# A merged cluster-and-expert stage: the root put behind the last Gelu, the experts' input normalised behind the mask, the gates divided in the final sum

## The chip, the core and the metric

The kernel runs on one core of a Trainium2 chip. The core has TensorE (PE in the profile), VectorE (DVE), ScalarE (ACT), GpSimd (POOL) and a queue for transfers (SP). The metric is the device time of one execution, in microseconds (us). Three runs of the kernel before took 1247.85, 1248.73 and 1253.55 us; the median is 1248.73. The profiled execution took 1250.29 us, of which the span from the first to the last instruction is 1248.5 us.

## The reference

A decoder of two layers on eight batches of 256 tokens, 256 wide: a causal attention, a cross attention, a quantised gated feed-forward, a second attention, and then the two blocks that the change touches. Each adds to x, and each begins with a layer norm of x.

- Clusters (the second cross attention): every one of a batch's 256 context tokens C is a cluster. For each token X: `sim = sigmoid(alpha*C.X + beta)`, the best cluster by argmax, a one-hot mask; per cluster `(sum of sim*mask*X + C) / (count + 1)`; then `X + sum over clusters of sim * that`.
- Experts (the second feed-forward): tokens of a batch are averaged, `logits = pooled @ gate_w.T + gate_b`, the two highest of 8 logits are kept, `gates = softmax` over them, every expert is `gelu(x @ w_e.T + b_e)`, and the result is the sum of `gates_e * expert_e`.

```python
sim_out = sim * one_hot(argmax(sim))
out_k = (einsum('bkt,btd->bkd', sim_out, X) + C) / (mask.sum(-1) + 1)
x = x + X + einsum('bkt,bkd->btd', sim, out_k)      # X = layernorm(x)
...
masked = where(logits < second_highest, -inf, logits)
gates = softmax(masked)
x = x + einsum('be,beso->bso', gates, gelu(einsum('bsd,eod->beso', layernorm(x), expert_w) + expert_b))
```

## The kernel before

Each engine has its own program, written by hand in its order; engines wait for each other by semaphores, and an instruction that waits holds up all that stand behind it on its engine. Five stages follow each other. The change touches the last one alone, which begins at about 1033 us.

That stage is a software pipeline over batches. Iteration n of a loop to B + 3 = 11 handles the clusters of batch n, the normalisation, pooling and routing of batch n-1, the eight experts of batch n-2, and the way out of batch n-3. The loops of the four engines have the same iterations. From n = 2 to n = 7 all four parts are there. For an iteration n the steps are:

- Clusters of n. PE multiplies tokens by clusters (`by_token`, L894). ACT takes the exponential of it (`exponential`, L1248, tile c_w). DVE finds the best cluster (`best_clusters`: c_w, c_least, c_best, c_cand, c_first, and the one-hot c_mask at L1762). PE also multiplies clusters by tokens (`by_cluster`, L904); ACT makes c_sim of it (`tangent`, L1256), POOL scales c_sim and adds c_xn to x (L2025, L2027). PE sums the tokens by cluster (`aggregate_tokens`, L915, which needs c_mask), DVE makes the new clusters (`new_clusters`, c_den and c_out, L1772 to L1778), PE spreads them (`spread`, L926), DVE adds them to x and takes mean and variance (`add_clusters`, L1786 to L1791). ACT takes the root of the variance (L1310, tile std).
- Experts' input of n-1. DVE normalises x (`normalise_wide`, L1797 to L1801, tile wide_xn), PE turns it (`turn_wide`), ACT and DVE keep it in two parts (m_hi, m_lo), DVE pools it (`pool_tokens`, L1809 to L1811), PE and DVE make the logits and their top (`route`, L947 and L1817 to L1822).
- Experts of n-2. PE multiplies expert e (`expert`, L540, twelve matmuls each) into one of three banks, ACT takes the Gelu (`hidden_units`, L1282, tile hidden), DVE adds it to acc with its gate (`sum_experts`, L1844 and L1847). `weigh` (L1827 to L1833) makes the gates. A bank is free again once its Gelu has run; a slot of hidden is free once its sum has run.
- Way out of n-3. PE turns acc back (`back`, L976), DVE adds it to x (`finish`, L1854, tile y), SP sends it out.

PE's `turn` (L885) of the next batch writes the bank that `back` used, and so waits for `finish`.

ACT holds one table of functions at a time. Exp and Tanh come from one, Gelu from another, Sqrt from a third; a change of table is an instruction of its own, ACT_TABLE_LOAD, which the compiler puts ahead of the function that needs it.

## Time and profile before

| | |
|---|---|
| three runs, us | 1247.85, 1248.73, 1253.55 |
| profiled execution, us | 1250.29 |
| its span, us | 1248.5 |
| PE busy | 1059.8 us, 85% of the span |
| DVE busy | 906.0 us, 73% |
| ACT busy | 717.6 us, 57% |
| POOL busy | 203.3 us, 16% |
| mean granted PE clock | 0.936 of 2.4 GHz |

The busy shares are means over five different stages and say little about the last. That stage lies from about 1033 us to the end. A line of the timeline gives the start of a group of like instructions, the time until the last of them ends, engine, line, operation, the tile that is written and those that are read, shape and count; in brackets stands how long the engine was idle before, and who ended it. As instructions of an engine overlap by some tens of ns, the step from one start to the next is the time that one costs.

### The profile page before, as it was taken

What the parts mean: (1) busy time and instruction counts of PE and PEld (TensorE: products, weight loads), DVE (VectorE), ACT (ScalarE), POOL (GpSimd) and SP (SyncE); (2) the same over time, 40 slices, a digit from 0 to 9 for tenths busy, and PEclk for the clock granted to TensorE, in tenths of its full rate; (3) what the DMA queues carried; (4) which work ended last, traced back from release to release, by engine and by line L of the source; (5) the groups of instructions that cost most, each with busy time, mean ns of one, the idle gap of its engine ahead of it and who ended that gap; (6) DMA issues with size and microseconds to landing.
All of it is one profiled execution on the core that took longest, in us unless ns stands there. A gap on an engine that the chain in (4) does not pass through costs nothing.

```text
span 1248.5 us, 26262 instructions
## 1 busy us (share of the span) xinstructions
PE 1059.8 (85%) x9380; PEld 846.7 (68%) x9380; DVE 906.0 (73%) x2226; ACT 717.6 (57%) x1558; POOL 203.3 (16%) x353
## 2 busy tenths in 40 slices
PE   4899999999997599999779920958999985799887
PEld 4688888888885477777544410857777754588887
DVE  6778778778765478888654788347888854687875
ACT  4666567567565256656553867224665642457666
POOL 1000000000000244444100220003333312300100
PEclk9899999999999789999979975979999996899999
DMA  8000000000003000000000000010000001000000
GB/s 337 1 2 2 0 0 0 0 0 0 0 1 120 0 2 2 2 2 2 1 0 1 0 0 0 0 68 1 2 2 2 2 1 68 1 9 10 18 9 27
DMA packets 6585, 21.70 MB, mean 17 GB/s; under 512 B 1504, under 2 KB 3808, under 8 KB 5472
## 3 DMA queue, kind: packets, MB, share of 16 engines
q1 hardware_dynamic: 6496, 20.48, 4.3%
q8 instruction: 59, 0.97, 0.3%
q14 instruction: 30, 0.25, 0.1%
HBM read 18.38 MB, written 2.10 MB: 16 GB/s over the span
## 4 chain that ended last, share of the span: by engine, by line
PE 57%; DVE 20%; issue 12%; ACT 6%; DVEq 3%; DMA 1%; SPq 0%; POOL 0%; ACTq 0%; POOLq 0%
PE bank L540 25%; PE duo L731 7%; PE bank L756 5%; PE duo L621 4%; PE duo L862 4%; DVE rowmax L1431 3%; PE bank L667 2%; PE bank L788 2%; PE bank L783 2%; PE bank L549 2%; DVE p L1444 1%; PE bank L646 1%; DVE gate L1679 1%; DVE peaks L1525 1%; DVE acc L1847 1%
## 5 line engine op out<-in xcount | busy, mean ns | idle before, releaser
L1525 DVE TENSOR_REDUCE peaks<-duo 128x4 f32<-128x1024 f32 x128 | 156.4, 1222 | 54.7 <-PE duo L731 51.8
L1085 ACT ACTIVATE p<-duo,rowmax 128x128 f32<-128x128 f32 (+1 forms) x256 | 106.0, 424 | 112.1 <-DVE rowmax L1431 111.3
L1119 ACT ACTIVATE pT<-duo 128x1024 f32<-128x1024 f32 x128 | 131.3, 1026 | 36.3 <-PE duo L737 27.0
L1431 DVE TENSOR_REDUCE rowmax<-duo 128x1 f32<-128x128 f32 (+1 forms) x256 | 78.9, 350 | 44.0 <-PE duo L621 43.8
L731 PE MATMUL duo<-hi,q 32*128 32x256 f32 x512 | 80.4, 330 | 9.9 <-DVE q_shift L1543 6.6
L862 PE MATMUL duo<-downT_w,up 128*128 128x256 f32 x192 | 43.7, 392 | 51.8 <-DVE up L1708 51.8
L737 PE MATMUL duo<-q,hi 32*128 32x256 f32 x512 | 80.4, 331 | 3.1 <-ACT pT L1119 3.1
L862 PEld LDWEIGHTS duo<-downT_w,up 128*128 128x128 f32 x192 | 37.8, 198 | 58.1 <-DVE up L1708 52.7
L1960 POOL TENSOR_SCALAR q_shift<-hi,top_rows 128x256 fp32r<-128x256 f32 x64 | 58.8, 919 | 109.7 <-ACT hi L1126 109.3
L731 PEld LDWEIGHTS duo<-hi,q 32*128 32x128 f32 x512 | 48.7, 184 | 37.9 <-issue 19.9
L1444 DVE TENSOR_SCALAR p<-p,rowinv 128x128 f32<-128x128 f32 (+1 forms) x256 | 70.4, 318 | 4.6
L1126 ACT ACTIVATE hi<-bank 128x512 fp32r<-128x512 f32 x64 | 38.3, 599 | 59.4 <-PE bank L540 59.4
L756 PE MATMUL bank<-pT,v 128*32 128x256 f32 x1024 | 68.5, 385 | 0.0
L731 PE MATMUL duo<-k_ones,q_shift 32*128 32x256 f32 x512 | 67.1, 278 | 0.0
L737 PE MATMUL duo<-q_shift,k_ones 32*128 32x256 f32 x512 | 66.6, 278 | 0.0
L1627 DVE TENSOR_REDUCE peak<-gate (+2 forms) x60 | 47.0, 786 | 25.5 <-ACT gate L1184 25.5
L1188 ACT ACTIVATE expertT_w<-gate,inv 128x512 int16 (+4 forms) x44 | 43.5, 994 | 36.2 <-DVE up L1708 17.9
L667 PE MATMUL bank<-pT,v 128*64 128x256 f32 (+1 forms) x512 | 55.7, 338 | 8.2 <-DVE mix_lo L1461 7.7
L1282 ACT ACTIVATE hidden<-bank,expert_b 128x256 f32<-128x256 f32 x128 | 51.7, 476 | 17.5 <-PE bank L540 17.1
L1144 ACT ACTIVATE weighed<-bank 128x256 f32<-128x256 f32 x64 | 24.6, 384 | 64.1 <-PE bank L756 64.1
L1925 POOL TENSOR_TENSOR x<-x,bo 128x512 f32 (+1 forms) x8 | 10.5, 1314 | 303.9 <-DVE wide_xn L1331 296.2
L1847 DVE SCALAR_TENSOR_TENSOR acc<-hidden,gates,acc 128x512 f32<-128x512 f32 x56 | 42.0, 750 | 23.1 <-ACT hidden L1282 20.3
(300 smaller groups left out, 3328.0 us busy)
## 6 DMA issues: line engine op xcount, KB each, us to landing
ctxT<-in_ctxT SPq DMA_DIRECT2D x1, 2048.0 KB, 8.2
expertT_w<-in_expertT SPq DMA_DIRECT2D x1, 2048.0 KB, 8.2
out<-y SPq DMA_DIRECT2D x8, 256.0 KB, 2.1
x<-in_x SPq DMA_DIRECT2D x1, 1792.0 KB, 9.5
c_tok<-in_c_tok SPq DMA_DIRECT2D x1, 1792.0 KB, 7.9
wq<-in_wq SPq DMA_DIRECT2D x1, 1024.0 KB, 5.8
wk<-in_wk SPq DMA_DIRECT2D x1, 1024.0 KB, 7.9
wv<-in_wv SPq DMA_DIRECT2D x1, 1024.0 KB, 11.4
```

What stands on the lines that cost most here:

```text
L540: last = pe.matmul(to, stationary[i](c), moving[j](c), start=(i, j, c) == (0, 0, 0), stop=(i, j) == PARTS[-1] and c == chunks - 1)
L667: last = pe.matmul(bank[5][g * rows:(g + 1) * rows, q0:S], a.v[:, kt, i, :], a.pT[:, i % a.ring, kt * S:(kt + 1) * S - q0], start=part == ...
L731: scored = pe.matmul(duo[0][:, to], (a.q, a.q_shift)[part][r, t, at], (a.hi[:, :, 1], a.k_ones)[part][r, t, :], start=part == 0, stop=part ...
L737: turned = pe.matmul(duo[1][:, to], (a.hi[:, :, 1], a.k_ones)[part][r, t, at], (a.q, a.q_shift)[part][r, t, :], start=part == 0, stop=part ...
L756: last = pe.matmul(bank[4][i * PAD:(i + 1) * PAD, 0:S], a.v[b % 2][:, kt, 4 * m + i, :], a.pT[:, (2 * n + i // 2) % 4, (i % 2 * TT + kt) * ...
L862: last = pe.matmul(bank[u][:, tt * D:(tt + 1) * D], o_stage[u][:, m, tt * P:(tt + 1) * P], downT_w[:, m, :], start=m == 0, stop=m == FT - 1)
L1085: last = act.activation(a.p[:, h % a.p_ring, col:col + nk], bank[SCORES_IN[h]][:, col:col + nk], ACT.Exp, bias=rowmax[:, h, qt:qt + 1], ac ...
L1119: act.activation(a.pT[:, g % 4, :], duo[1][:], ACT.Exp).then_inc(s.exp, 1)
L1431: last = dve.tensor_reduce(rowmax[:, h, qt:qt + 1], bank[SCORES_IN[h]][:, col:col + nk], AX, ALU.max, negate=True)
L1444: last = dve.tensor_scalar(at, at, rowinv[:, last_h, qt:qt + 1], None, ALU.mult)
L1525: dve.tensor_reduce(a.peaks[:, g // 2 % 2, g % 2 * 2:g % 2 * 2 + 2, :].rearrange("p i q -> p (i q)"), duo[0][:].rearrange("p (q k) -> p q ...
L1960: pool.tensor_scalar(a.q_shift[:, t, :], a.hi[:, t, 0, :], top_rows[:], None, ALU.mult)
```

## The change

Four edits, all in the last stage.

- The order of the loops. PE: `turn_wide` moves from ahead of `aggregate_tokens` to behind expert 3, and `route` from ahead of `spread` to behind expert 5, which now stands between the two. ACT: `keep_wide` moves behind the Gelu of expert 3 in the same way, and the root moves from between the Gelus of experts 4 and 5 to behind that of expert 7. DVE: `best_clusters` now stands ahead of `normalise_wide`; `new_clusters` stands ahead of the sum of expert 2, and `normalise_clusters`, `pool_tokens`, sum 3, `add_clusters`, sum 4 and `route` follow in this order.
- The slots of hidden are four (KEPT) instead of three; the banks stay three (TILES).
- The gates are not divided by their sum any more; `finish` multiplies the turned sum of experts by ginv instead, in one instruction with the addition. ginv is made behind the sum of expert 1.
- The comparison with the second highest logit (in_top) is not an instruction of `route` any more, but part of the one that masks the gates in `weigh`.

```diff
 # PE
-            if 1 <= n <= B:
-                turn_wide(n - 1)
             if n < B:
                 aggregate_tokens(n)
             if n + 1 < B:
                 turn(n + 1)
             if experts_of is not None:
                 expert(n - 2, 3)
+            if 1 <= n <= B:
+                turn_wide(n - 1)
+            if experts_of is not None:
                 expert(n - 2, 4)
-            if 1 <= n <= B:
-                route(n - 1)
             if n < B:
                 spread(n)
             if experts_of is not None:
-                for e in range(5, E):
+                expert(n - 2, 5)
+            if 1 <= n <= B:
+                route(n - 1)
+            if experts_of is not None:
+                for e in range(6, E):
                     expert(n - 2, e)
 # ACT
-            if k >= TILES:
-                act.wait_ge(mo.summed, k - TILES + 1)
+            if k >= KEPT:
+                act.wait_ge(mo.summed, k - KEPT + 1)
...
-                for e in range(3, 5):
+                hidden_units(n - 2, 3)
+            if 1 <= n <= B:
+                keep_wide(n - 1)
+            if experts_of is not None:
+                for e in range(4, E):
                     hidden_units(n - 2, e)
             if n < B:
                 act.wait_ge(mo.var, n + 1)
                 act.activation(std[:, n * TT:(n + 1) * TT], moments[:, n * TT:(n + 1) * TT, 1], ACT.Sqrt,
                                bias=eps_col[:]).then_inc(mo.std, 1)
-            if experts_of is not None:
-                for e in range(5, E):
-                    hidden_units(n - 2, e)
 # DVE, weigh and finish
-            dve.tensor_tensor(gates[:, n, :], gates[:, n, :], in_top[:, n, :], ALU.mult)
+            dve.scalar_tensor_tensor(out=gates[:, n, :], in0=logits[:, n, :], scalar=top[:, n, 1:2], in1=gates[:, n, :],
+                                     op0=ALU.is_ge, op1=ALU.mult)
             dve.drain()
             dve.tensor_reduce(gsum[:, n:n + 1], gates[:, n, :], AX, ALU.add)
-            dve.drain()
-            dve.reciprocal(ginv[:, n:n + 1], gsum[:, n:n + 1])
-            dve.drain()
-            dve.tensor_scalar(gates[:, n, :], gates[:, n, :], ginv[:, n:n + 1], None, ALU.mult)
-            dve.drain()
...
+            dve.scalar_tensor_tensor(out=y[n % 2][:], in0=turn_bank[:].rearrange("p (t d) -> p t d", t=TT),
+                                     scalar=ginv[:, n:n + 1], in1=x[:, n * TT:(n + 1) * TT, :], op0=ALU.mult,
+                                     op1=ALU.add).then_inc(mo.y, 1)
```

On ACT, the end of an iteration from the Gelu of expert 4 to the next exponential; before, the root (std) stands between the Gelus and brings two table loads with it:

```order
L1282 ACTIVATE hidden<-bank,expert_b 128x256
L1310 ACT_TABLE_LOAD
L1310 ACTIVATE std<-moments,eps_col 128x2 [waits m_var]
L1282 ACT_TABLE_LOAD [waits m_summed]
L1282 ACTIVATE hidden<-bank,expert_b 128x256 [waits m_made]
L1282 ACTIVATE hidden<-bank,expert_b 128x256
L1282 ACTIVATE hidden<-bank,expert_b 128x256 [waits m_summed,m_made]
L1282 ACTIVATE hidden<-bank,expert_b 128x256
L1282 ACTIVATE hidden<-bank,expert_b 128x256 [waits m_summed,m_made]
L1282 ACTIVATE hidden<-bank,expert_b 128x256
L1248 ACT_TABLE_LOAD [waits c_mask]
L1248 ACTIVATE c_w<-duo,sim_neg 128x512 [waits c_by_token]
```

And now, from the Gelu of expert 6 on:

```order
L1285 ACTIVATE hidden<-bank,expert_b 128x256 [waits m_summed,m_made]
L1285 ACTIVATE hidden<-bank,expert_b 128x256
L1285 ACTIVATE hidden<-bank,expert_b 128x256 [waits m_summed,m_made]
L1285 ACTIVATE hidden<-bank,expert_b 128x256
L1315 ACT_TABLE_LOAD
L1315 ACTIVATE std<-moments,eps_col 128x2 [waits m_var]
L1251 ACT_TABLE_LOAD [waits c_mask]
L1251 ACTIVATE c_w<-duo,sim_neg 128x512 [waits c_by_token]
```

One of the two Gelu loads of an iteration is gone, and the load for the root stands between the last Gelu and the load for the exponential.

On DVE, from the mask to the new clusters of an iteration, before:

```order
L1762 TENSOR_SCALAR c_mask<-c_cand,c_first 128x256 x2
L1827 TENSOR_TENSOR gates<-gates,in_top 128x8
L1829 TENSOR_REDUCE gsum<-gates 128x1
L1831 RECIPROCAL ginv<-gsum 128x1
L1833 TENSOR_SCALAR gates<-gates,ginv 128x8
L1844 TENSOR_SCALAR acc<-hidden,gates 128x512
L1854 TENSOR_TENSOR y<-x,duo 128x512
L1847 SCALAR_TENSOR_TENSOR acc<-hidden,gates,acc 128x512 x2
L1772 TENSOR_SCALAR c_den<-duo 128x1
```

And now:

```order
L1764 TENSOR_SCALAR c_mask<-c_cand,c_first 128x256 x2
L1799 RECIPROCAL rstd<-std 128x2
L1333 TENSOR_SCALAR wide_xn<-x,moments,rstd 128x256 x2
L1828 SCALAR_TENSOR_TENSOR gates<-logits,top,gates 128x8
L1831 TENSOR_REDUCE gsum<-gates 128x1
L1841 TENSOR_SCALAR acc<-hidden,gates 128x512
L1851 SCALAR_TENSOR_TENSOR y<-duo,ginv,x 128x512
L1844 SCALAR_TENSOR_TENSOR acc<-hidden,gates,acc 128x512
L1868 RECIPROCAL ginv<-gsum 128x1
L1774 TENSOR_SCALAR c_den<-duo 128x1
```

The three instructions of `normalise_wide` have moved in between the mask and the gates; two small ones of the gates and one sum have left the stretch.

On PE in iteration 1, where there are no experts yet, from `aggregate_tokens` of batch 1 to `by_token` of batch 2, before (c_xm and c_mask are the operands of the aggregation, pooled_b the pooled tokens that `route` waits for, c_out the new clusters that `spread` waits for):

```order
L915 MATMUL duo<-c_xm,c_mask 128x257 x3
L549 MATMUL duo<-ident,c_xn 128x128 [waits c_xT,c_xn]
L549 MATMUL duo<-ident,c_xn 128x128 x3
L947 MATMUL duo<-routerT,pooled_b 128x8 [waits c_xT,m_pooled]
L947 MATMUL duo<-routerT,pooled_b 128x8
L926 MATMUL duo<-c_out,c_sim 128x256 [waits c_out,c_sim,c_e]
L926 MATMUL duo<-c_out,c_sim 128x256 x3
L894 MATMUL duo<-ctxT,c_xnT 128x256 [waits c_added,c_xT]
```

And now:

```order
L915 MATMUL duo<-c_xm,c_mask 128x257 x3
L549 MATMUL duo<-ident,c_xn 128x128 [waits c_xT,c_xn]
L549 MATMUL duo<-ident,c_xn 128x128 x3
L549 MATMUL bank<-ident,wide_xn 128x128 [waits m_xn]
L549 MATMUL bank<-ident,wide_xn 128x128 x3
L926 MATMUL duo<-c_out,c_sim 128x256 [waits c_out,c_sim,c_e]
L926 MATMUL duo<-c_out,c_sim 128x256 x3
L947 MATMUL duo<-routerT,pooled_b 128x8 [waits c_xT,m_pooled]
L947 MATMUL duo<-routerT,pooled_b 128x8
L894 MATMUL duo<-ctxT,c_xnT 128x256 [waits c_added,c_xT]
```

`spread` no longer stands behind `route`, and `turn_wide` stands behind the aggregation.

## Rows read from the trace of the kernel before

**Rows 1.** Windows: stretch, its length, busy PE, PEld, DVE, ACT, POOL, PEclk, DMA.

```profile
1076.00:1078.00 2.00, 2.00 (x6) 1.73 (x7) 1.34 (x6) 0.00 (x0) 0.00 (x0) 0.50 0.00 0
...
1200.00:1220.00 20.00, 16.60 (x122) 15.38 (x121) 15.56 (x41) 12.24 (x24) 1.90 (x2) 1.00 0.04 14
```

**Rows 2.** Timeline of ACT: exponentials of batches 2, 4, 7; iteration 4 between.

```profile
1083.31 0.78 ACT L1248 ACTIVATE c_w<-duo,sim_neg 128x512 f32<-128x512 f32 x1
...
1128.37 0.78 ACT L1248 ACTIVATE c_w<-duo,sim_neg 128x512 f32<-128x512 f32 x1
...
1139.92 0.84 ACT L1282 ACTIVATE hidden<-bank,expert_b 128x256 f32<-128x256 f32 x2 [0.57 <-PE bank L540]
...
1145.89 0.29 ACT L1310 ACTIVATE std<-moments,eps_col 128x2 f32<-128x2 f32 x1 [3.83 <-DVE moments L1337]
1146.21 1.28 ACT L1282 ACT_TABLE_LOAD   x1
...
1149.82 1.28 ACT L1248 ACT_TABLE_LOAD   x1
...
1196.49 0.78 ACT L1248 ACTIVATE c_w<-duo,sim_neg 128x512 f32<-128x512 f32 x1
```

**Rows 3.** Timeline of DVE in iteration 4: input normalised, mask, gates, way out.

```profile
1128.25 0.74 DVE L1331 TENSOR_SCALAR wide_xn<-x,moments,rstd 128x256 f32<-128x256 f32 x2
...
1132.22 1.97 DVE L1762 TENSOR_SCALAR c_mask<-c_cand,c_first 128x256 f32<-128x256 f32 x2
1134.12 0.15 DVE L1827 TENSOR_TENSOR gates<-gates,in_top 128x8 f32<-128x8 f32 x1
...
1135.20 0.49 DVE L1844 TENSOR_SCALAR acc<-hidden,gates 128x512 f32<-128x512 f32 x1
1135.60 0.68 DVE L1854 TENSOR_TENSOR y<-x,duo 128x512 f32<-128x512 f32 x1
1136.20 1.60 DVE L1847 SCALAR_TENSOR_TENSOR acc<-hidden,gates,acc 128x512 f32<-128x512 f32 x2
```

**Rows 4.** Timeline of POOL in iteration 4.

```profile
1132.74 1.30 POOL L2027 TENSOR_TENSOR x<-x,c_xn 128x512 f32<-128x512 f32 x1
```

**Rows 5.** Timeline of PE in iteration 4, from the aggregation to the next batch.

```profile
1134.35 1.98 PE L915 MATMUL duo<-c_xm,c_mask 128*128 128x257 f32 x8 [0.64 <-DVE c_mask L1762]
1136.43 0.63 PE L549 MATMUL duo<-ident,c_xn 128*128 128x128 f32 x4
1136.81 0.48 PE L540 MATMUL bank<-m_hi,expert_hi 128*128 128x256 f32 x2
...
1141.30 0.61 PE L947 MATMUL duo<-routerT,pooled_b 128*128 128x8 f32 x4 [1.41 <-DVE pooled_b L1811]
1141.77 1.97 PE L926 MATMUL duo<-c_out,c_sim 128*128 128x256 f32 x8
1143.39 0.58 PE L540 MATMUL bank<-m_hi,expert_hi 128*128 128x256 f32 x2
...
1147.66 1.89 PE L894 MATMUL duo<-ctxT,c_xnT 128*128 128x256 f32 x8
```

**Rows 6.** Timeline of iteration 1: PE, then DVE, then POOL.

```profile
1075.38 1.02 PE L947 MATMUL duo<-routerT,pooled_b 128*128 128x8 f32 x4 [4.37 <-DVE pooled_b L1811]
1076.25 3.51 PE L926 MATMUL duo<-c_out,c_sim 128*128 128x256 f32 x8
1080.70 1.97 PE L894 MATMUL duo<-ctxT,c_xnT 128*128 128x256 f32 x8 [0.94 <-DVE x L1786]
...
1071.47 2.27 DVE L1778 TENSOR_SCALAR c_out<-c_out,c_rden 128x256 f32<-128x256 f32 x2
...
1070.98 2.34 POOL L2034 TENSOR_TENSOR expert_lo<-expertT_w,expert_hi 128x1024 fp32r<-128x1024 f32 x1
```

**Rows 7.** Timeline of PE: `route` in iterations 7 and 8.

```profile
1209.30 0.61 PE L947 MATMUL duo<-routerT,pooled_b 128*128 128x8 f32 x4 [2.03 <-DVE pooled_b L1811]
...
1225.57 0.61 PE L947 MATMUL duo<-routerT,pooled_b 128*128 128x8 f32 x4
```

More of the change, by code:

```diff
@@ L55 @@
 ONE = 2.0 ** -40
-TILES = 3
+TILES, KEPT = 3, 4
 QMAX = 2.0 ** 15 - 1
@@ L275, in build_in @@
         m_hi, m_lo = ([sb(f"m_{part}{u}", [P, DC, S], F32R, here) for u in range(2)] for part in ("hi", "lo"))
-        hidden = sb("hidden", [P, TILES, O // P, S], F32, here)
+        hidden = sb("hidden", [P, KEPT, O // P, S], F32, here)
     wideT = sb("wideT", [P, DC, B * S])
@@ L418, in build_in @@
         pooled_b = pair("pooled_b", [P, DC, P])
-        logits, top, shifted, in_top, gates = (sb(n, [P, B, E], F32, here) for n in ("logits", "top", "shifted", "in_top", "gates"))
+        logits, top, shifted, gates = (sb(n, [P, B, E], F32, here) for n in ("logits", "top", "shifted", "gates"))
         gsum, ginv = (sb(n, [P, B], F32, here) for n in ("gsum", "ginv"))
@@ L1278, in hidden_units @@
             act.wait_ge(mo.made, k + 1)
-            if k >= TILES:
-                act.wait_ge(mo.summed, k - TILES + 1)
+            if k >= KEPT:
+                act.wait_ge(mo.summed, k - KEPT + 1)
             for oc in range(O // P):
-                last = act.activation(hidden[:, k % TILES, oc, :], tile_banks[k % TILES][:, oc * S:(oc + 1) * S], ACT.Gelu,
+                last = act.activation(hidden[:, k % KEPT, oc, :], tile_banks[k % TILES][:, oc * S:(oc + 1) * S], ACT.Gelu,
                                       bias=expert_b[:, e * (O // P) + oc:e * (O // P) + oc + 1])
@@ L1821, in route @@
             dve.tensor_scalar(shifted[:, n, :], logits[:, n, :], top[:, n, 0:1], None, ALU.subtract).then_inc(mo.shifted, 1)
[L1822 removed]
         def weigh(n):
             dve.wait_ge(mo.e, n + 1)
[L1827 removed]
+            dve.scalar_tensor_tensor(out=gates[:, n, :], in0=logits[:, n, :], scalar=top[:, n, 1:2], in1=gates[:, n, :],
+                                     op0=ALU.is_ge, op1=ALU.mult)
             dve.drain()
             dve.tensor_reduce(gsum[:, n:n + 1], gates[:, n, :], AX, ALU.add)
[L1830 to L1834 removed]
         def sum_experts(n, e):
             k = n * E + e
[L1839 removed]
+            to, frm, by = acc[n % 2][:], hidden[:, k % KEPT], gates[:, n, e:e + 1]
             dve.wait_ge(mo.hidden, k + 1)
@@ L1869, in _ @@
                 sum_experts(n - 2, 1)
-                sum_experts(n - 2, 2)
+                dve.reciprocal(ginv[:, n - 2:n - 1], gsum[:, n - 2:n - 1])
             if n < B:
                 new_clusters(n)
+            if experts_of is not None:
+                sum_experts(n - 2, 2)
+            if n + 2 < B:
+                normalise_clusters(n + 2)
             if 1 <= n <= B:
@@ L1876, in _ @@
                 sum_experts(n - 2, 3)
+            if n < B:
+                add_clusters(n)
+            if experts_of is not None:
                 sum_experts(n - 2, 4)
```

14 lines of the change are left out of this document (2 added, 12 removed).

## The prediction

> **What bounds the kernel now.** I read the page first. The change touches the last stage alone, so the busy shares of the whole span decide nothing; the row of slices shows only that PE is busier there than anything else. The second view was the windows: in the steady part of the stage PE is busy 16.6 of 20 us at a granted clock of 1.00, so it is near its limit and not at it; in iteration 1, where there are no experts yet, the clock is 0.50 [rows 1]. The third was the chain of waits, which in the steady part runs through ACT's root, table loads and exponential, DVE's search for the best cluster, and DVE's sums, with little of PE in it. The timelines then gave the loop.
>
> The exponential of batch 2 starts at 1083.31, that of batch 7 at 1196.49: five iterations of 22.64 us on average [rows 2]. Iteration 4 shows what they are made of. From the exponential (1128.37) to the aggregation on PE (1134.35) are 5.98 us, all of it DVE's search for the mask [rows 2, 5]. Then DVE makes gates, sums, new clusters, pooled tokens, and the variance. The root starts at 1145.89, having waited for DVE; behind it stand a Gelu load, six Gelus, an Exp load, and the next exponential at 1149.82 + 1.28 = 1151.10 [rows 2]. So the loop is DVE and ACT in series. PE has two waits in it, 0.64 us for the mask and 1.41 us for the pooled tokens [rows 5]. PE's own work is thus 22.64 - 0.64 - 1.41 = 20.6 us per iteration.
>
> **The loop after the change.** The root no longer stands ahead of the Gelus of experts 5 to 7, and one Gelu load goes. But the next exponential must now wait for expert 7's Gelu, for a Sqrt load, the root and an Exp load. Expert 7 is PE's last work of the iteration. So PE's work from the aggregation on enters the chain, and DVE's part behind the mask leaves it. Its length, from rows of iteration 4:
>
> - Exponential to aggregation, 5.98 us as now. DVE has its search first in both orders: before, the normalisation ended at 1128.25 + 0.74, ahead of the search.
> - Aggregation to `turn`, 2.08 us now (1134.35 to 1136.43). `turn` starts 0.15 us behind the end of y (1135.60 + 0.68), so it waits for `finish` [rows 3, 5]. In the new order y is later. The normalisation comes between mask and gates: two instructions of 0.74 us together and a reciprocal as small as the 0.15 us one of the gates, about 0.9 us. The gates get shorter: four small instructions took 1134.12 to 1135.20, 1.08 us, and two of them go with their drains, some 0.6 us. y becomes an instruction of the kind of the sums, up to 1.60 / 2 against 0.68 us. Together 0.35 us later.
> - `turn` to the end of expert 7. `turn` takes 0.38 us (1136.43 to 1136.81). Experts 5 to 7 take 4.27 us (1143.39 to 1147.66), 1.42 each, so five take 7.12; they stand in more pieces than now, which I price at 0.2. `turn_wide` is four transposes like `turn`, 0.38; `spread` 1.62, `route` 0.47 [rows 5]. Sum 10.17 us, if neither `spread` nor `route` waits. `spread` needs the new clusters: DVE makes them one sum earlier than now, and PE comes to it two experts and two transposes later than the aggregation. `route` needs the pooled tokens, which now have `spread` and expert 5 (3.0 us) as cover where PE waits 1.41 us today.
> - Expert 7 to the exponential. Experts 3 and 4 would end by the same rate at 1136.81 + 2.84 = 1139.65, and the Gelu starts at 1139.92, 0.27 later. The Gelu takes 0.84, a load 1.28, the root with its step 0.32 (1145.89 to 1146.21), a load 1.28 [rows 2, 5]. Sum 3.99 us.
>
> The loop is 5.98 + 2.08 + 0.35 + 10.17 + 3.99 = 22.57 us, against 22.64. What the reorder frees on DVE is given back on ACT and PE. PE's wait for the pooled tokens goes, but its wait for the mask grows from 0.64 to about 1.6 us. Five iterations gain 0.35 us, and the first of them, where nothing goes out yet and `turn` has no y to wait for, some 0.3 more: **0.6 us**. The price of the pieces and of y is uncertain by 0.3 us an iteration either way, so this term lies between -2.1 and +0.9 us.
>
> **Iteration 1.** Here PE has idle time, and `route` stands ahead of `spread`. The new clusters are ready at 1071.47 + 2.27 = 1073.74, but `spread` starts at 1076.25, behind `route`, which waited until 1075.38 for the pooled tokens [rows 6]. Nothing but this order holds `spread`. In the new order it starts at about 1073.85, 2.4 us earlier, and the addition to x, the root and the next exponential follow. What may take some of it back is the clock: it was at 0.50 during this `spread` [rows 1], whose eight rows took 3.51 us, while the next `by_token` ran in 1.97 [rows 6]. If `by_token` starts 2.4 us earlier at the low level it takes 1.54 us more, of which 1083.31 - 1080.70 - 1.97 = 0.64 is hidden by the load ahead of the exponential [rows 2, 6]. That leaves 1.5 us. I take the middle, **1.9 us**.
>
> The normalisation of batch 0 now runs here behind the mask, while POOL splits the experts' weights. The c_out pair beside a POOL instruction took 2.27 us, a pair of the same kind and size alone 0.74 [rows 3, 6], so it may cost 1.5 us more. It lies beside the aggregation, and c_out itself was held until POOL's instruction ended (1070.98 + 2.34 = 1073.32); so I price it at nothing. Without that cover it takes up to 1.9 of the gain, and the term is between 0 and 2.4 us. By the Trainium skill (SBUF — State Buffer, section "SBUF: two separate sides") VectorE and GpSimd share a port pair that one instruction holds to its end, and the other blocks. The c_out pair, which ends 0.42 us after POOL's instruction, agrees. By that rule the normalisation ends with POOL's instruction at hand, before c_out is let go, and the term stays as it is.
>
> **The tail.** In iteration 8 there are no clusters. `route` starts at 1225.57, and three experts follow it on PE [rows 7]; in the new order two do, 1.42 us less. `route` itself waits for pooled tokens that depend on expert 0's Gelu. That now follows Gelu, Sqrt load, root, Exp load and Gelu load where it followed a Gelu load, six Gelus and two loads; my chain from the exponential of batch 7 has `route` 0.2 us earlier. I take **1.6 us**, with bounds of 0.6 and 2.3. The last iteration keeps its order.
>
> **Edits priced at nothing.** The fourth slot of hidden: in the new order a Gelu's slot is free long before its expert is made. The reciprocal of the gate sum and the sums moved behind: DVE has its idle time, 22.57 us against some 18 of work, ahead of the next exponential. The variance, no longer on the chain, is ready some 4 us before the root wants it; if that cover were gone, each us late is a us per iteration.
>
> **Sum.** 0.6 + 1.9 + 1.6 = 4.1 us. On the profiled execution's 1250.29 this is 1246.2. That execution was 1.6 us above the median of the runs, 1248.73; on the median it is **1244.6 us**, 0.3% less.
>
> **Rivals.**
>
> - PE becomes the bound, or the chain is shorter than I make it. For: PE works 20.6 us of 22.64 and loses both its waits if the mask comes early enough. Against: the exponential hangs on expert 7, and two table loads lie between. At PE's floor five iterations gain 10.2 us, with 3.5 from the ends 13.7: 1235.0. Half way it is 1240. Chance 0.25.
> - The moved normalisation collides with POOL in every iteration. For: c_mask takes 1.97 us for a pair where 0.74 is usual, beside POOL's addition, and the normalisation now stands right behind it. Against: POOL ends at 1132.74 + 1.30 = 1134.04, and the next instruction on DVE started at 1134.12 [rows 3, 4]. The price is 1.5 us on y, `turn` and the loop in six iterations, 9.2 us: 1253.8, slower than before. It decides from 0.7 us per iteration on. By the same rule of the Trainium skill the collision would need POOL to outlast c_mask; here c_mask ends behind it. Chance 0.07.
> - PE's clock falls in the longer wait for the mask. In iteration 1, behind a wait of 4.37 us, the clock was 0.50; in iteration 7, with one of 2.03, it stayed at 1.00 [rows 1, 6, 7]. My wait is 1.6. If it fell, the aggregation or `spread` takes 3.51 instead of 1.97 us; at one or two of these per iteration 8 to 15 us: 1252 to 1260. Chance 0.06.
>
> **How the numbers follow.** My own case has 0.62, with 1242 to 1248 as its range. A measurement of this kernel tells about 0.5% (6.2 us) from no change. Faster than 1242.5 are most of the first rival and a little of my case: 0.28. Slower than 1255 is most of the third rival and part of the second: 0.06. The rest, 0.66, is within. The range of 1240 to 1250 leaves out the far half of the first rival and the other two.
>
> **What would show it.** Right: exponentials some 22.5 us apart, a wait of PE for c_mask of 1.5 to 2 us and none for pooled_b, the root following the last Gelu with no wait for DVE's moments; the exponential of batch 2 1.5 to 2.4 us earlier; two experts behind the last `route`. Wrong: exponentials under 22 us apart, a root that waits for moments, a wide_xn pair of 2 us, or a clock below 1.00 in the steady part.

## The result and the profile after

The changed kernel took 1241.71 us (median of four runs, 1239.94 to 1242.0). The kernel before took 1249.95 us beside it (four runs, 1247.85 to 1253.55). The ratio is 0.9933, with an interval of 0.9907 to 0.9958: the change makes the kernel 0.7% faster. Runs of one kernel lie some us apart (55 further runs of the kernel before: 1244.68 us at a mean granted clock of 0.942 to 1253.78 us at 0.935), and only one execution of each kernel was profiled.

The forecast was 1244.6 us and "within 0.5%". The time lies in the range of 1240 to 1250, the sign of the sum is right, and the likeliest case missed: the gain is about twice the 4.1 us of the sum, and beyond the 0.5%.

The profiled execution, the fastest of the four, took 1239.94 us, 10.35 less than that of before; the medians are 8.2 us apart. Its span is 1238.1 us against 1248.5. From the starts of the eight exponentials:

| stretch | before, us | after, us | difference | forecast |
|---|---|---|---|---|
| start of the span to exponential 0 | 1040.05 | 1038.84 | -1.2 | 0 |
| iteration 0 | 21.43 | 18.13 | -3.3 | 0 |
| iteration 1 | 21.83 | 19.38 | -2.45 | -1.9 |
| five iterations, 2 to 7 | 113.18 | 111.49 | -1.7 | -0.6 |
| exponential 7 to the end | 52.01 | 50.26 | -1.75 | -1.6 |

The first row lies in stages that the change does not touch.

The loop first. The timeline of ACT has the columns of [rows 2]; the exponentials are c_w of batches 2, 4 and 7:

```profile
1076.35 0.78 ACT L1251 ACTIVATE c_w<-duo,sim_neg 128x512 f32<-128x512 f32 x1
...
1116.80 0.84 ACT L1285 ACTIVATE hidden<-bank,expert_b 128x256 f32<-128x256 f32 x2 [0.57 <-PE bank L540]
1117.66 1.28 ACT L1315 ACT_TABLE_LOAD   x1
1118.95 0.30 ACT L1315 ACTIVATE std<-moments,eps_col 128x2 f32<-128x2 f32 x1
1119.27 1.28 ACT L1251 ACT_TABLE_LOAD   x1
1120.56 0.78 ACT L1251 ACTIVATE c_w<-duo,sim_neg 128x512 f32<-128x512 f32 x1
...
1187.84 0.78 ACT L1251 ACTIVATE c_w<-duo,sim_neg 128x512 f32<-128x512 f32 x1
```

The root stands behind the last Gelu and waits for nothing; in [rows 2] it waited 3.83 us for DVE's moments. Load, root and load stand in a row ahead of the exponential. PE, DVE and POOL of the iteration that begins at 1120.56, to be held against [rows 5], [rows 3] and [rows 4]:

```profile
1126.53 1.98 PE L915 MATMUL duo<-c_xm,c_mask 128*128 128x257 f32 x8 [1.63 <-DVE c_mask L1764]
1128.88 0.63 PE L549 MATMUL duo<-ident,c_xn 128*128 128x128 f32 x4 [0.38 <-DVE y L1851]
...
1132.61 1.89 PE L926 MATMUL duo<-c_out,c_sim 128*128 128x256 f32 x8
...
1135.75 0.51 PE L947 MATMUL duo<-routerT,pooled_b 128*128 128x8 f32 x4
...
1139.03 1.89 PE L894 MATMUL duo<-ctxT,c_xnT 128*128 128x256 f32 x8
```

```profile
1124.42 1.96 DVE L1764 TENSOR_SCALAR c_mask<-c_cand,c_first 128x256 f32<-128x256 f32 x2
...
1126.53 0.73 DVE L1333 TENSOR_SCALAR wide_xn<-x,moments,rstd 128x256 f32<-128x256 f32 x2
...
1127.99 0.74 DVE L1851 SCALAR_TENSOR_TENSOR y<-duo,ginv,x 128x512 f32<-128x512 f32 x1
...
1124.93 1.30 POOL L2028 TENSOR_TENSOR x<-x,c_xn 128x512 f32<-128x512 f32 x1
```

PE's wait for the mask is 1.63 us where it was 0.64, `spread` and `route` wait for nothing, and the normalisation takes 0.73 us for its pair: POOL's addition (to 1126.23) is over before it begins. The clock, in a row of windows as in [rows 1], stays at its high level:

```profile
1120.00:1140.00 20.00, 18.00 (x129) 16.76 (x127) 16.79 (x42) 11.69 (x25) 1.88 (x2) 1.00 0.04 14
```

Iteration 1, with the columns of [rows 6]: PE first, then DVE, then POOL.

```profile
1065.00 3.76 PE L915 MATMUL duo<-c_xm,c_mask 128*128 128x257 f32 x8 [6.95 <-DVE c_mask L1764]
1068.56 1.06 PE L549 MATMUL duo<-ident,c_xn 128*128 128x128 f32 x4
1069.41 1.06 PE L549 MATMUL bank<-ident,wide_xn 128*128 128x128 f32 x4
1070.84 1.97 PE L926 MATMUL duo<-c_out,c_sim 128*128 128x256 f32 x8 [0.36 <-DVE c_out L1780]
...
1073.74 1.97 PE L894 MATMUL duo<-ctxT,c_xnT 128*128 128x256 f32 x8 [0.15 <-DVE x L1788]
...
1059.12 2.13 DVE L1758 SCALAR_TENSOR_TENSOR c_cand<-c_w,c_least,descend 128x256 f32<-128x256 f32 x2
...
1065.01 3.35 DVE L1333 TENSOR_SCALAR wide_xn<-x,moments,rstd 128x256 f32<-128x256 f32 x2
...
1065.83 2.38 POOL L2035 TENSOR_TENSOR expert_lo<-expertT_w,expert_hi 128x1024 fp32r<-128x1024 f32 x1
```

`spread` starts 0.36 us behind PE's last transposes and no longer stands behind `route`. It also takes 1.97 us where it took 3.51. But the aggregation waits 6.95 us for the mask and takes 3.76 us: the pair c_cand of the search took 2.13 us, where it took 0.86 before.

### The profile page after: what moved, and what is told of

Read it like the earlier page. It is cut to its first block, busy times and chain, and to the rows that moved or that the text cites. A ratio compares the mean times of both kernels' runs of the same rounds, so it can differ in the third digit from the quotient of the medians.

```text
span 1238.1 us, 26215 instructions
## 1 busy us (share of the span) xinstructions
PE 1052.0 (85%) x9380; PEld 841.3 (68%) x9380; DVE 902.9 (73%) x2210; ACT 711.9 (57%) x1552; POOL 203.7 (16%) x353
## 4 chain that ended last, share of the span: by engine, by line
PE 61%; DVE 18%; issue 11%; ACT 6%; DVEq 3%; DMA 1%; SPq 0%; POOL 0%; ACTq 0%; POOLq 0%
PE bank L540 28%; PE duo L731 7%; PE bank L756 5%; PE duo L621 4%; PE duo L862 4%; DVE rowmax L1433 3%; PE bank L667 2%; PE bank L549 2%; PE bank L788 2%; PE bank L783 2%; DVE peaks L1527 1%; DVE p L1446 1%; PE bank L646 1%; DVE gate L1681 1%; PE duo L615 1%
## 5 line engine op out<-in xcount | busy, mean ns | idle before, releaser
L1433 DVE TENSOR_REDUCE rowmax<-duo 128x1 f32<-128x128 f32 (+1 forms) x256 | 78.9, 350 | 43.4 <-PE duo L621 43.2
L540 PE MATMUL bank<-m_hi,expert_hi 128*128 128x256 f32 x256 | 56.4, 301 | 1.0 <-ACT hidden L1285 1.0
```

The lines of the kernel that those rows point to most:

```text
L540: last = pe.matmul(to, stationary[i](c), moving[j](c), start=(i, j, c) == (0, 0, 0), stop=(i, j) == PARTS[-1] and c == chunks - 1)
L1433: last = dve.tensor_reduce(rowmax[:, h, qt:qt + 1], bank[SCORES_IN[h]][:, col:col + nk], AX, ALU.max, negate=True)
```

## Experiments: which edit is worth what

Twelve kernels ran. The table holds their times and what one profiled execution of each says of the stage. A ratio is to the runs of the kernel before that were taken beside it, whose medians were 1249.95 (after), 1249.26 (e1 to e4), 1247.62 (e5 to e8) and 1249.32 us (e9 to e12). "Pace" is a fifth of the time from exponential 2 to exponential 7; "tail" is exponential 7 to the end; the last three columns belong to the second group of experiments.

| kernel | median us | ratio to before, interval | pace | tail | iteration 0 | iteration 1 | spread of iteration 0 |
|---|---|---|---|---|---|---|---|
| before | 1249.95 | | 22.64 | 52.01 | 21.43 | 21.83 | 3.75 |
| after | 1241.71 | 0.9933 (0.9907-0.9958) | 22.30 | 50.26 | 18.13 | 19.38 | 1.97 |
| e1, root back | 1233.85 | 0.9874 (0.985-0.9898) | 21.11 | 49.78 | 18.16 | 19.32 | 1.96 |
| e2, normalisation first | 1239.21 | 0.9917 (0.9901-0.9934) | 21.84 | 50.24 | 18.15 | 19.39 | 1.97 |
| e3, root alone | 1253.62 | 1.0034 (1.0019-1.0048) | 23.23 | 54.39 | 21.26 | 21.52 | 3.75 |
| e4, gates alone | 1245.16 | 0.9964 (0.9952-0.9977) | 21.86 | 53.01 | 21.36 | 21.60 | 3.75 |
| e5, e1 and e2 | 1231.72 | 0.9862 (0.9835-0.9888) | 20.61 | 49.47 | 21.53 | 17.99 | 3.75 |
| e6, three slots | 1240.30 | 0.9934 (0.9913-0.9954) | 22.30 | 50.13 | 17.99 | 19.32 | 1.96 |
| e7, order alone | 1243.63 | 0.9962 (0.9943-0.9981) | 22.87 | 50.47 | 18.12 | 19.32 | 1.97 |
| e8, POOL behind the mask | 1245.31 | 0.9977 (0.9964-0.999) | 22.26 | 50.19 | 21.38 | 20.41 | 3.75 |
| e9, e8 and 0.8 us | 1244.21 | 0.9953 (0.9939-0.9968) | 22.23 | 50.27 | 21.55 | 20.51 | 3.75 |
| e10, before and 1.5 us | 1251.93 | 1.002 (1.0006-1.0034) | 22.56 | 53.64 | 18.58 | 24.59 | 1.97 |
| e11, e5 and 1.5 us | 1236.06 | 0.989 (0.9874-0.9907) | 20.65 | 49.49 | 22.02 | 19.31 | 3.73 |
| e12, spread ahead of route | 1246.51 | 0.9976 (0.9959-0.9992) | 22.68 | 51.61 | 21.37 | 22.89 | 3.75 |

Theory A is the prediction's: the loop is one chain, whose links are DVE's search, PE from the aggregation to expert 7, and ACT's two loads and root. Each edit then has a price of its own on that chain.

**e1: the changed kernel with the root put back between the Gelus of experts 4 and 5.**

```diff
                 keep_wide(n - 1)
             if experts_of is not None:
-                for e in range(4, E):
-                    hidden_units(n - 2, e)
+                hidden_units(n - 2, 4)
             if n < B:
                 ...
+            if experts_of is not None:
+                for e in range(5, E):
+                    hidden_units(n - 2, e)
```

> The changed kernel with one edit undone: the root stands between the Gelus of experts 4 and 5 again, everything else stays. Theory A (the chain): in the changed kernel the root and its load lie on the path from expert 7 to the next exponential. Undone, the root hangs on DVE's variance, which ends 15.85 us behind the exponential; 15.85 + 0.32 root + 1.29 load + 2.30 three Gelus + 1.29 load = 21.05 us per iteration against 22.42, and some 1 us less in the tail: 6 to 8 us faster than the changed kernel, about 1234 us. Theory B (the gain came from moving the root: one table load less): the load is back on ACT's path, 1.3 to 1.6 us per iteration: 8 to 10 us slower than the changed kernel, about 1250 us.

Measured: 1233.85 us, 7.9 below the changed kernel, at a pace of 21.11, as A has it. PE and ACT of one iteration:

```profile
1125.14 1.98 PE L915 MATMUL duo<-c_xm,c_mask 128*128 128x257 f32 x8 [0.36 <-DVE c_mask L1766]
...
1135.44 0.30 ACT L1314 ACTIVATE std<-moments,eps_col 128x2 f32<-128x2 f32 x1 [1.88 <-DVE moments L1341]
...
1140.66 0.78 ACT L1251 ACTIVATE c_w<-duo,sim_neg 128x512 f32<-128x512 f32 x1
```

The root waits for DVE again, and still the loop is shorter. From the aggregation DVE needs 10.3 us to the root (11.5 in the kernel before: 1145.89 - 1134.35), and ACT 5.2 from there to the exponential, together 15.5. In the changed kernel PE needs 12.5 us from the aggregation to the end of expert 7 (1139.03 - 1126.53), and ACT 4.0 from there, together 16.5. DVE's part had become shorter by the same change, and the moved root doesn't use it. The move costs the changed kernel 1.2 us in each iteration.

**e3: the kernel before with the root behind the last Gelu and nothing else.**

```diff
-                for e in range(3, 5):
+                for e in range(3, E):
                     hidden_units(n - 2, e)
             if n < B:
                 ...
-            if experts_of is not None:
-                for e in range(5, E):
-                    hidden_units(n - 2, e)
```

> The kernel before with one edit alone: the root behind the last Gelu. Theory A: the chain goes through PE, which still waits for the pooled tokens ahead of route: 12.93 to route, 0.47 + 1.62 + 4.27 to the end of expert 7, 3.99 to the exponential, 23.3 us per iteration against 22.64; 3 to 5 us slower than the kernel before. Theory B: one load less per iteration is the gain, 5 to 8 us faster than the kernel before.

Measured: 1253.62 us, 4.4 slower than the runs of before beside it, as A has it. One iteration shows why:

```profile
1127.52 0.30 ACT L1310 ACTIVATE std<-moments,eps_col 128x2 f32<-128x2 f32 x1
...
1142.05 0.61 PE L947 MATMUL duo<-routerT,pooled_b 128*128 128x8 f32 x4 [1.41 <-DVE pooled_b L1808]
```

The root waits for nothing, as in the changed kernel. But the old order of PE keeps its 1.41 us behind the pooled tokens, and PE is now a link of the chain: what cost nothing in [rows 5] is on the path. The five iterations account for 3.0 us. The tail is 2.4 us longer, part of it by the clock: in iteration 7 PE waits 2.02 us ahead of `route`, and the clock then falls to 0.50 (granted in the us from 1213).

**e4: the kernel before with the two edits of the gates and nothing else** (the comparison inside `weigh`, the division inside `finish`, as in the diff of the change).

> The kernel before with the edits of the gates alone: the comparison inside the mask of the gates, the division in the final sum. Theory A: DVE's chain of the kernel before, on which gates, sums and route lie, is shorter by about 0.5 us per iteration: 2.5 to 4 us faster than the kernel before, about half or less of the whole gain. Theory D (the gates are the whole gain and the order gives nothing): 8 us faster. If the sums behind the mask were covered: no difference.

Measured: 1245.16 us, 4.1 below the runs of before beside it (1249.26), just above A's 2.5 to 4 and half of D's 8. The four small instructions of [rows 3] stood on DVE's chain between mask and variance. y starts 0.80 us behind the gates instead of 1.48:

```profile
1132.29 0.21 DVE L1826 SCALAR_TENSOR_TENSOR gates<-logits,top,gates 128x8 f32<-128x8 f32 x1
...
1133.09 0.75 DVE L1849 SCALAR_TENSOR_TENSOR y<-duo,ginv,x 128x512 f32<-128x512 f32 x1
```

**e2: the changed kernel with the normalisation ahead of the search again.**

```diff
+            if 1 <= n <= B:
+                normalise_wide(n - 1)
             if n < B:
                 best_clusters(n)
-            if 1 <= n <= B:
-                normalise_wide(n - 1)
```

> The changed kernel with one edit undone: on DVE the normalisation of the experts' input stands ahead of the search for the best cluster again. Theory A: the search still starts with the exponential, since the root comes 1.6 us ahead of it; y comes 0.9 us earlier, so turn no longer waits for it: 0.3 to 0.5 us per iteration in four of them, 1.5 to 2.5 us faster than the changed kernel, about 1239.5 us. Theory C (moving the normalisation behind the mask was a source of the gain): the search starts later by up to 1 us per iteration, 3 to 6 us slower, 1245 to 1248 us.

Measured: 1239.21 us, 2.5 below the changed kernel, at a pace of 21.84, as A has it. `turn` no longer waits for y, as the normalisation no longer stands between mask and gates:

```profile
1127.61 1.98 PE L915 MATMUL duo<-c_xm,c_mask 128*128 128x257 f32 x8 [1.62 <-DVE c_mask L1764]
1129.43 0.60 PE L549 MATMUL duo<-ident,c_xn 128*128 128x128 f32 x4
```

From the aggregation to `turn` are 1.82 us, against 2.35 in the changed kernel.

**e7: the changed kernel with the old gates**, that is the order, the moved root and the slots without the other two edits.

> The changed kernel with the old gates: compared in route, divided by their sum in weigh, and a plain addition at the end. It thus has the new order, the moved root and the four slots alone. Theory A (in the new order the gates' instructions lie partly behind PE's wait, and only what stands ahead of the final sum y counts): y some 0.2 to 0.4 us later in each iteration, 1 to 2 us above the changed kernel, about 1243 us. Theory B (the gates' edit is worth as much here as in the kernel before, where alone it gave 4.1 us): about 1245.8 us.

Measured: 1243.63 us, 1.9 above the changed kernel, which is A's number. By the ratios (0.9962 against 0.9933) it is 3.6 us above, nearer to B's 4.1, so the time does not decide. In the profile the pace is 0.57 higher, not 0.2 to 0.4, as `turn` waits longer for y (0.38 us in the changed kernel):

```profile
1131.08 0.63 PE L549 MATMUL duo<-ident,c_xn 128*128 128x128 f32 x4 [0.99 <-DVE y L1856]
```

So A has the place and not the size. Order, root and slots without the gates give a loop that is slower than before, 22.87 against 22.64. The gates' edit is what carries the loop below.

**e6: the changed kernel with three slots** (`KEPT` = 3).

> The changed kernel with three slots of hidden instead of four. Theory A (no Gelu of the changed kernel waits for a slot, the bank decides): within 1 us of the changed kernel's 1241.7 us. Theory B (the fourth slot carries part of the gain, as the sums of DVE come late behind the clusters' work): 2 us or more slower.

Measured: 1240.30 us and the same pace to 0.01 us. The fourth slot is worth nothing, as A has it.

**e5: e1 and e2 together.**

> The changed kernel with two of its moves taken back: the root between the Gelus of experts 4 and 5, and the normalisation of the experts' input ahead of the choice of clusters. Theory A (the chain from exponential to exponential ends on DVE and ACT while PE has slack): the root back alone gave a pace of 21.1 us, the normalisation first alone 21.85 against 22.42, so the chain would come to about 20.2 us; but PE's own instructions of an iteration take about 20.5 us, so PE becomes the bound. Pace 20.5 to 20.7, and 2.5 to 3 us below the kernel with the root alone put back, about 1231 us. Theory B (the two gains are one and the same idle time of PE): the pace stays at 21.1, about 1234 us.

Measured: 1231.72 us, 1.4% below the kernel before and the lowest median of all, though its interval overlaps that of e1. The pace separates the two: 20.61 against 21.11, A and not B. In a window of its loop PE is busy nearly throughout:

```profile
1100.00:1120.00 20.00, 19.67 (x143) 18.66 (x142) 17.35 (x43) 14.73 (x29) 1.91 (x2) 1.00 0.04 14
```

The one wait that the timeline of PE marks there is 0.33 us for c_mask. Against the 18.00 us of the changed kernel this is PE's bound, and 20.6 us is what the prediction had worked out for PE alone. The profile of this kernel had a long iteration 0. Those three us are the subject of the next group.

Over the five iterations the prices are, in us against the kernel before: gates alone -3.9 (109.30 against 113.18), root alone +3.0 (116.15), order with the root +1.2 (114.34), all -1.7. The whole bundle gains less in the loop than its two edits of the gates do alone.

## Experiments: the first two iterations

Iteration 0 went from 21.43 to 18.13 us, though its order is not touched. In the changed kernel (timelines of DVE and PE, then windows with PE alone, whose columns are length, busy PE, PEclk, DMA share, GB/s):

```profile
1042.71 2.42 DVE L1764 TENSOR_SCALAR c_mask<-c_cand,c_first 128x256 f32<-128x256 f32 x2
...
1045.28 3.77 PE L915 MATMUL duo<-c_xm,c_mask 128*128 128x257 f32 x8 [4.16 <-DVE c_mask L1764]
...
1051.45 1.97 PE L926 MATMUL duo<-c_out,c_sim 128*128 128x256 f32 x8 [1.56 <-DVE c_out L1780]
```

```profile
1043.00:1044.00 1.00, 0.00 (x0) 0.64 0.00 0
...
1050.00:1051.00 1.00, 0.00 (x0) 0.94 0.00 0
```

And in the kernel before:

```profile
1043.92 1.78 DVE L1762 TENSOR_SCALAR c_mask<-c_cand,c_first 128x256 f32<-128x256 f32 x2
...
1045.85 3.35 PE L915 MATMUL duo<-c_xm,c_mask 128*128 128x257 f32 x8 [3.15 <-DVE c_mask L1762]
...
1053.00 3.75 PE L926 MATMUL duo<-c_out,c_sim 128*128 128x256 f32 x8 [3.36 <-DVE c_out L1778]
```

```profile
1045.00:1046.00 1.00, 0.15 (x1) 0.62 0.00 0
...
1048.00:1049.00 1.00, 1.00 (x4) 0.67 0.00 0
...
1052.00:1053.00 1.00, 0.00 (x1) 0.53 0.00 0
```

In both the clock falls while PE waits for the mask. In the kernel before the aggregation begins about 0.6 us behind that fall (0.62 is granted in the us from 1045, so the fall is at about 1045.24), the clock rises within it and falls again ahead of `spread`. In the changed kernel it begins 2.0 us behind the fall, runs at the low level throughout, and the clock rises as its transposes are done: `spread` runs at the high level. Theory A of this group: the moment at which the first aggregation meets the clock decides iteration 0, not the order. Theory B: the order does.

**e8: POOL waits for the mask before it splits the weights in iterations 0 and 1.** In the changed kernel DVE's two mask instructions take 2.42 us beside POOL.

```diff
             if n < 2:
+                pool.wait_ge(cl.mask, n + 1)
                 expert_parts(2 * n)
                 expert_parts(2 * n + 1)
```

> The changed kernel in which POOL, in iterations 0 and 1, splits the experts' weights only once the mask of that iteration has been made. It tests why iteration 0, whose order the change leaves alone, took 18.1 us instead of 21.4. Theory A (POOL's copies hold up the two mask instructions of DVE in the changed kernel, the aggregation starts later by 0.7 us, and its matmuls meet TensorE's clock at another moment, so that the spread behind them runs at the high clock): the mask pair takes about 1.6 us instead of 2.4, the aggregation starts about 5.6 us behind the first exponential instead of 6.4, the spread takes 3.5 us or more at the low clock, the first step is about 21.3 us again, and the kernel takes about 3 us longer, 1244.5 us. Theory B (something else about the changed kernel makes iteration 0 short): the first step stays at 18.1 us or falls by the 0.7 us, 1241 to 1242 us.

Measured: 1245.31 us, 3.6 above the changed kernel (5.5 by the ratios), with the same loop and tail. Its profiled execution, at 1241.89 us, came to the stage 2.7 us sooner than that of the changed kernel. The rows:

```profile
1040.02 1.48 DVE L1764 TENSOR_SCALAR c_mask<-c_cand,c_first 128x256 f32<-128x256 f32 x2
...
1041.64 3.77 PE L915 MATMUL duo<-c_xm,c_mask 128*128 128x257 f32 x8 [3.38 <-DVE c_mask L1764]
...
1049.05 3.75 PE L926 MATMUL duo<-c_out,c_sim 128*128 128x256 f32 x8 [2.79 <-DVE c_out L1780]
```

The mask pair starts 3.9 us behind the first exponential in both, but takes 1.48 us and not 2.42; the aggregation begins 5.50 us behind that exponential (1036.14) instead of 6.44, `spread` takes 3.75 us, and iteration 0 is 3.25 us longer: each as A has it. Iteration 1 is 1.03 us longer too; there `by_token` ran at the low level:

```profile
1074.14 3.75 PE L894 MATMUL duo<-ctxT,c_xnT 128*128 128x256 f32 x8 [0.29 <-DVE x L1788]
```

**e9: e8 with 0.8 us of work ahead of the mask of iteration 0** (the reduction c_first is done twice).

```diff
             dve.tensor_reduce(c_first[u][:], c_cand[u][:], AX, ALU.max)
             dve.drain()
+            for _ in range(1 if n == 0 else 0):
+                dve.tensor_reduce(c_first[u][:], c_cand[u][:], AX, ALU.max)
+                dve.drain()
```

> The kernel of e8, whose POOL leaves the mask instructions of iterations 0 and 1 alone, with 0.8 us of work added to DVE ahead of them in iteration 0: one reduction is done twice. Theory A (what counts is how far behind the fall of TensorE's clock the first aggregation begins, not what delays it; the aggregation of e8 began 1.0 us behind the fall, that of the changed kernel 1.65 us): the aggregation begins 1.7 to 1.9 us behind the fall, the clock rises as it ends, the spread of iteration 0 takes 1.97 us instead of 3.75, the first step is 18.1 to 18.3 us instead of 21.4, and the kernel with more work is some 3 us faster than e8, about 1242 us. Theory B (POOL's copies or the order, not the moment): first step 21.4 + 0.8 = 22.2 us, about 1246 us.

Measured: 1244.21 us; iteration 0 took 21.55 us, by neither theory. POOL's addition (1045.09 to 1046.35) now ended 0.41 us into the mask pair, which took 0.82 us instead of 1.48:

```profile
1045.94 0.82 DVE L1767 TENSOR_SCALAR c_mask<-c_cand,c_first 128x256 f32<-128x256 f32 x2
```

What was added was given back there. The aggregation began at 1046.90, about 1.3 us behind the fall (0.81 is granted in the us from 1045) and not 1.7 to 1.9, so A's condition was not met: the run is a miss that decides nothing between them. (Read in this way e8 began 1.4 us and the changed kernel 2.0 us behind it, not the 1.0 and 1.65 of the expectation.)

**e10: the kernel before with 1.5 us of the same work** (the reduction three times).

> The kernel before with 1.5 us of work added to DVE ahead of the mask of iteration 0: one reduction is done three times. Nothing else differs. Theory A (the moment of the first aggregation decides; in the kernel before it began 0.25 us behind the fall of the clock): the first step takes some 18.5 to 19 us instead of 21.4, the second is longer by up to 1 us, and the kernel with more work is 1.5 to 3 us faster than the kernel before. Theory B (iteration 0 is short because of the changed order): the first step takes 22.9 us, and the kernel is 1.5 us slower.

Measured: 1251.93 us, 2.6 slower than the runs beside it (1249.32), nearer to B's 1.5 slower than to A's 1.5 to 3 faster. Iteration 0 took 18.58 us, as A has it and B has not: 2.85 us less with more work. But iteration 1 took 24.59, 2.8 more than before, where A gave up to 1:

```profile
1074.36 1.02 PE L947 MATMUL duo<-routerT,pooled_b 128*128 128x8 f32 x4 [2.71 <-DVE pooled_b L1814]
1075.23 3.76 PE L926 MATMUL duo<-c_out,c_sim 128*128 128x256 f32 x8
1079.93 3.69 PE L894 MATMUL duo<-ctxT,c_xnT 128*128 128x256 f32 x8 [0.94 <-DVE x L1789]
...
1209.26 0.63 PE L947 MATMUL duo<-routerT,pooled_b 128*128 128x8 f32 x4 [2.02 <-DVE pooled_b L1814]
```

PE stands still for 2.71 us ahead of `route`, and `spread` and `by_token` of iteration 1 both run at the low level. In the changed kernel the aggregation, `turn` and `turn_wide` follow each other without a gap, the clock rises as they end, and both run at the high one. The last line is iteration 7: behind this wait the clock fell to 0.50 (granted in the us from 1210), and the tail is 1.6 us longer than in the profile of before.

So the moment decides iteration 0 (A), but a short iteration 0 is no gain by itself. Taken together, iterations 0 and 1 last 43.2 us here against 43.3 in the kernel before; all five profiles with the old order (before, e3, e4, e10, and e12 with its one move) lie between 42.8 and 44.3 us, all nine with the new one between 37.3 and 42.1. That the order keeps the gain is read from these sums; no run changes the whole order and nothing else.

**e11: e5 with the same 1.5 us.**

> The kernel of e5 (root between the Gelus, normalisation first) with 1.5 us of work added to DVE ahead of the mask of iteration 0. Its profile showed a first step of 21.5 us and a second of 18.0. Theory A: first step 18.5 to 19 us, second 18 to 19.4, so 1 to 2.5 us faster than e5, about 1230 us. Theory B: 1.5 us slower, about 1233 us.

Measured: 1236.06 us, 4.3 above e5, worse than either theory. The mask now fell beside a cast and a subtraction of POOL's and took 3.37 us for the pair, against 1.88 in e5. The aggregation began 4.3 us behind the fall of the clock, and the clock rose only as `spread` ended.

**e12: the kernel before with `spread` ahead of `route` on PE.**

```diff
+            if n < B:
+                spread(n)
             if 1 <= n <= B:
                 route(n - 1)
-            if n < B:
-                spread(n)
```

> The kernel before with one thing moved: on PE the spread stands ahead of route. Theory A (the spread waits for c_out, which DVE makes behind its own route, which waits for PE's route): DVE's order holds c_out until its route is done, so PE's order alone frees nothing or little: 0 to -1 us, 1248 to 1249.5 us. Theory B (route ahead of spread on PE is what made iteration 1 long): iteration 1 2.4 us shorter, about 1246 us.

Measured: 1246.51 us, which is B's number, from runs of 1242.32 to 1252.05 us. The profile is of the slowest of them, and its iteration 1 is 1.1 us longer than before:

```profile
1074.84 3.75 PE L926 MATMUL duo<-c_out,c_sim 128*128 128x256 f32 x8 [2.89 <-DVE c_out L1778]
...
1079.29 0.17 DVE L1817 TENSOR_TENSOR logits<-duo,router_b 128x8 f32<-128x8 f32 x1 [3.01 <-PE duo L947]
...
1081.52 3.75 PE L894 MATMUL duo<-ctxT,c_xnT 128*128 128x256 f32 x8 [2.27 <-DVE x L1786]
...
1085.31 0.78 ACT L1248 ACTIVATE c_w<-duo,sim_neg 128x512 f32<-128x512 f32 x1 [1.20 <-PE duo L894]
```

`spread` is let go at once, 2.35 us earlier behind its exponential than in the kernel before. But now `route` stands behind it, DVE waits 3.01 us for the logits, and the addition to x, which stands behind DVE's `route`, starts only 0.1 us earlier behind the exponential (18.3 us against 18.4). PE's order needs DVE's order with it. The rest is the clock: `by_token` took 3.75 us where it took 1.97, and the next exponential waited 1.20 us for it. The run doesn't decide between A and B, as its times spread over 10 us.

In the fourteen profiles one thing goes together. Where the first aggregation began 0.5 to 1.4 us behind the fall of the clock (before, e3, e4, e5, e8, e9, e12), `spread` of iteration 0 took 3.75 us. Where it began 1.5 to 2.1 us behind (after, e1, e2, e6, e7, e10), it took 1.97. In e11, 4.3 us behind, it took 3.73. These are distances between an aggregation's start and a fall that is read from a window's granted clock, as above and the nearest two are single executions, e8 at 1.4 and e10 at 1.5 us.

## Why the prediction was right, and where it was wrong

- **The chain of the loop: its four steps within 0.08 us of the forecast, its sum too long by 0.14 us.** Exponential to aggregation: 5.97 us (forecast 5.98). Aggregation to `turn`: 2.35 (2.43). `turn` to the end of expert 7: 10.15 (10.17). From there to the exponential: 3.96 (3.99). The loop is 22.43 us against 22.57.
- **The loop term: its size missed.** 1.7 us and not 0.6, beyond its upper bound of 0.9. The term is a small difference of two numbers near 22.6, so a chain that is wrong by 0.14 us an iteration gives 0.6 us in four. The first of the five took 21.83 us, 0.7 less than before, where I gave 0.3.
- **Iteration 1: `spread` was let go from behind `route`, as forecast, but the parts of the gain are others** (2.45, forecast 1.9, bound 2.4). From the exponential of batch 1 (1061.48 before, 1056.97 after) to `spread` are 13.87 us where there were 14.77: it starts 0.9 us earlier, not 2.4. The search and the mask met POOL, the aggregation came 8.03 us behind the exponential instead of 6.26, and it ran at the low level, 3.76 us instead of 2.42. The other 1.54 us come from `spread` itself, 1.97 instead of 3.51. I took the clock for a loss, `by_token` early at the low level; here it was a gain, and that the number came near is luck. The loss that I priced shows in e8 and e9: the same order of PE, `by_token` at 3.75 and 3.72 us, and an iteration 1 that is 1.4 and 1.3 us shorter than before, where I gave 1.5 with that loss. So the order alone does not bring the high level. Iterations 0 and 1 together, with a long iteration 0, take 1.5 us less than before in e8, 1.2 in e9 and 3.7 in e5.
- **The normalisation beside POOL in iteration 1: right.** It took 3.35 us for the pair instead of 0.73 and delayed nothing, as `c_out` had to wait for the aggregation anyway. By the Trainium skill (SBUF — State Buffer, section "SBUF: two separate sides"), where an instruction of VectorE that needs the pair of ports shared with GpSimd meets one of GpSimd's, the one that starts first holds the pair to its end and the other blocks. The trace agrees: the pair ends at 1068.36, 0.15 us behind POOL's instruction (1065.83 + 2.38 = 1068.21).
- **Iteration 0: the step that failed.** I gave it nothing, because its order stays. In the profile it is the largest term, 3.3 us. e8 puts it back, at 3.25 us in its profile (and 1.03 in iteration 1), and costs 3.6 us in the timed runs with loop and tail unchanged, so some three us of the gain hang on it. I had seen the low clock of iteration 1 and priced it there alone. What I should have asked is where the early iterations stand to the clock at all, and given both levels of `spread` as bounds: 3.75 - 1.97 = 1.8 us for each of `spread` and `by_token`.
- **The tail: right.** 1.75 us, forecast 1.6. `route` of iteration 8 starts 28.64 us behind exponential 7 where it was 29.08, 0.44 earlier (forecast 0.2), and two experts follow.
- **The edits priced at nothing: right** for the slots (e6); no run takes the moved reciprocal and sums alone.
- **The rivals.** PE did not become the bound here; it does in e5, at the 20.6 us that the prediction gave as PE's own work. The normalisation met POOL in iteration 1 only. The clock did not fall in PE's 1.63 us of waiting. The wait's length is not what made that safe: with PE's old order, in iteration 7 of e3, e4 and e10, the clock fell to 0.50 behind waits of 2.02, 1.40 and 2.02 us ahead of `route`, and in the kernel before it did not behind one of 2.03. So this rival was likelier than a comparison of waits made it.

What stays open: how much of iteration 0's gain the change itself makes. The changed kernel and the four experiments nearest to it (e1, e2, e6, e7) had a short one in their profiles and e5 a long one; before, e3, e4 and e12 had long ones. In the short ones the aggregation comes 6.3 to 6.9 us behind the first exponential, in the long ones 5.5 to 5.9 (in e11 8.9). In the changed kernel POOL's cast meets the mask and makes it late; POOL in turn starts behind PE's `by_cluster`, which runs faster or slower with the clock. What sets the clock's phase at the start of the stage was not tried.

## What to carry to other kernels

Price the edits of a bundle one by one on the chain that it makes, not on the chain that it finds: here the gates alone gain 4.1 us, the root alone loses 4.4, and the bundle without the root's and the normalisation's move (e5) is 1.4% faster than before where the whole bundle gains 0.7%. Here the instruction that needs a table of its own was better put where its engine waits anyway, since its load then lies in the wait; behind the last work it waits for nothing in the trace and is still on the path, at 1.2 us an iteration. Where an iteration is short of work, ask at which level of the clock each group of matmuls will run: in iteration 1 the faster `spread` was worth 1.54 us and its earlier start 0.9.

## What the runs showed of the hardware

- A pair of mask instructions of one shape on DVE took 0.82 us beside the last 0.41 us of POOL's addition (e9), 1.48 beside 1.06 us of it (e8), 2.42 beside that and a cast (after) and 3.37 beside a cast and a subtraction (e11). The price of a meeting is set by what POOL happens to be doing.
- More work made an iteration shorter: 1.5 us of added reductions in the kernel before took iteration 0 from 21.43 to 18.58 us (e10), as the clock then rose ahead of `spread`. Iteration 1 took it back.
- In a stretch at the high level the clock fell behind a wait of PE of only 1.40 us ahead of `route` (e4, iteration 7; 0.66 granted in the us from 1205, 0.50 in the next), and it stayed high through waits of 2.03 us (before) and 1.63 us (after).
